# Down stage and last token tile of a Mamba-2, MLP and octonion feed-forward layer: where two splits are queued, how many tiles run ahead, and how the last tile is cut

**Profile.** One profiled execution on the slowest core, in us unless ns is written; L12 is line 12 of the kernel. 1 busy time (PEld: TensorE's weight loads), 2 busy tenths in 40 slices (PEclk: granted clock), 3 DMA queues, 4 the chain that ended last, 5 costly groups with the idle time before them and its releaser, 6 DMA issues.

```text
span 491.3 us, 6069 instructions
## 1 busy us (share of the span) xinstructions
PE 473.3 (96%) x2169; PEld 381.5 (78%) x2169; DVE 276.5 (56%) x418; ACT 172.9 (35%) x275; POOL 240.0 (49%) x228
## 2 busy tenths in 40 slices
PE   6999989999899999999999899999999999999995
PEld 5978866675578888888888688888788888888884
DVE  3787997689966972535546652234874212213443
ACT  6568656243222433352353422332024332331000
POOL 5423879678751658778878321232213334333010
PEclk9999999999999999999999999999999999999999
DMA  8320144001100101211211146772111120000111
GB/s 294 139 62 26 43 147 141 18 1 43 45 0 1 56 31 47 81 44 43 85 43 43 43 139 176 175 174 63 41 34 34 37 44 9 2 0 0 65 43 64
DMA packets 32473, 31.66 MB, mean 64 GB/s; under 512 B 15552, under 2 KB 25792, under 8 KB 32448
## 3 DMA queue, kind: packets, MB, share of 16 engines
q1 hardware_dynamic: 32448, 31.34, 21.2%
HBM read 27.06 MB, written 4.26 MB: 64 GB/s over the span
## 4 chain that ended last, share of the span: by engine, by line
PE 61%; issue 15%; POOL 12%; DVE 7%; ACT 3%; DMA 1%; SPq 0%; POOLq 0%; DVEq 0%; ACTq 0%
PE ps L906 10%; PE ps L908 10%; PE ps L907 10%; PE ps L1235 8%; PE ps L1234 8%; PE ps L1266 4%; PE ps L1264 4%; POOL QL L576 2%; POOL Q L566 2%; POOL Q L569 2%; DVE xn L1280 2%; POOL RH L468 1%; DVE yg L1434 1%; POOL Q L567 1%; PE ps L914 1%
## 5 line engine op out<-in xcount | busy, mean ns | idle before, releaser
L1234 PE MATMUL ps<-AH,GU 128*128 128x512 f32 (+1 forms) x184 | 69.7, 382 | 0.0
L1235 PE MATMUL ps<-AL,GU 128*128 128x512 f32 (+1 forms) x184 | 69.3, 380 | 0.0
L906 PE MATMUL ps<-AH,WH 128*128 128x512 f32 (+1 forms) x160 | 60.9, 381 | 0.9 <-DVE AL L334 0.9
L908 PE MATMUL ps<-AH,WL 128*128 128x512 f32 (+1 forms) x160 | 59.7, 373 | 0.0
L907 PE MATMUL ps<-AL,WH 128*128 128x512 f32 (+1 forms) x160 | 59.6, 373 | 0.0
L604 POOL TENSOR_TENSOR FL<-gbuf,FH 128x512 fp32r<-128x512 f32 x22 | 28.5, 1294 | 50.2 <-ACT FH L887 50.2
L1626 DVE SCALAR_TENSOR_TENSOR gbuf<-ps,oscale,gbuf 128x512 f32<-128x512 f32 x22 | 16.5, 751 | 55.9 <-PE ps L1235 55.9
L906 PE MATMUL ps<-WH,AH 128*128 128x512 f32 x112 | 43.8, 391 | 0.5 <-DVE AL L1575 0.5
L908 PE MATMUL ps<-WH,AL 128*128 128x512 f32 x112 | 43.6, 389 | 0.0
L907 PE MATMUL ps<-WL,AH 128*128 128x512 f32 x112 | 43.6, 389 | 0.0
L1575 DVE TENSOR_TENSOR AL<-hraw,AH 128x1024 fp32r<-128x1024 f32 x12 | 21.5, 1832 | 37.2 <-ACT AH L861 37.2
(11 more groups left out here) (201 smaller groups left out, 1079.4 us busy)
## 6 DMA issues: line engine op xcount, KB each, us to landing
wraw<-w_stream SPq DMA_DIRECT2D x25, 512.0 KB, 3.3
GU<-gu_table SPq DMA_DIRECT2D x64, 88.0 KB, 2.7
out<-xr SPq DMA_DIRECT2D x8, 256.0 KB, 2.0
xr<-x_rows SPq DMA_DIRECT2D x3, 512.0 KB, 6.5
oraw<-oct_raw SPq DMA_DIRECT2D x1, 1056.0 KB, 9.4
wraw<-w_out SPq DMA_DIRECT2D x2, 512.0 KB, 3.5
DN<-dn_table SPq DMA_DIRECT2D x32, 32.0 KB, 1.9
gu_table<-tpos SPq DMA_DIRECT2D x2, 352.0 KB, 4.0
```

The source lines that it names most:

```text
L906: pe.matmul(out_ap, sH, mH, start=start, stop=False)
L908: return pe.matmul(out_ap, sL, mH, start=False, stop=stop)
L1234: pe.matmul(bank, w, AH[:, t, tokens], start=t == 0, stop=False)
L1235: mm = pe.matmul(bank, w, AL[:, t, tokens], start=False, stop=t == KT - 1)
```

**Old kernel.**

| what | value |
| --- | --- |
| median time | 491.89 us |
| the profiled execution's own time | 493.04 us |
| its span | 491.3 us, 6069 instructions |
| TensorE busy | 473.3 us, 96% of the span |
| VectorE, ScalarE, GpSimd busy | 56%, 35%, 49% |
| mean granted TensorE clock | 0.995 of full speed |
| 128x512 matmul: one, and start to start | 0.39 us, 0.23 us |
| 128x256 matmul: one, and start to start | 0.28 us, 0.12 us |
| last matmul starts, ends | 485.34 us, 485.73 us |
| last normalisation starts, ends | 488.31 us, 488.86 us |
| stores of out, 256 KB each | 8, median 2.0 us from issue to landing |

**Computes.**

```python
h   = res + mamba2(rmsnorm(x, ln1_w), ...)            # Mamba-2 mixer
h2  = rmsnorm(h, ln2_w)
mlp = silu(h2 @ gate_w.T) * (h2 @ up_w.T) @ down_w.T  # inner width 1792
x   = _layernorm(x + (h + mlp))

# octonion linear: M = einsum('jik,jod->koid', S_OCT, ternary(W)); y = einsum('...id,koid->...ko', x, M)
hid = silu(oct_ternary_linear(x, w_gate)) * oct_ternary_linear(x, w_up)   # 8 x 170 wide
x   = _layernorm(x + oct_ternary_linear(hid, w_down))
```

**Change tried.** It has three parts. The two low halves that `shared_sums` made between u2 and u3 in the last gate pair are made after c21 (those of the last up pair stay). In the last two down blocks the second-to-last block is run for five token tiles instead of four before the last block starts. The last token tile of the octonion down product is computed as two groups of 256 columns in two PSUM banks; its residual add, moments, normalisation and store are each done in two halves, with one aggregate of the moments.

```diff
@@ sync
-            for n in range(TILES):
+            for n in range(TILES - 1):
                 sync.wait_ge(y_rows, n + 1)
                 sync.dma_start(out[tile(n), :], xr[:, n, :]).then_inc(y_out, 16)
-            sync.wait_ge(y_out, 16 * TILES)
+            for q in range(2):
+                cols = slice(q * D // 2, (q + 1) * D // 2)
+                sync.wait_ge(y_rows, TILES + q)
+                sync.dma_start(out[tile(TILES - 1), cols], xr[:, TILES - 1, cols]).then_inc(y_out, 16)
+            sync.wait_ge(y_out, 16 * (TILES + 1))
@@ tensor
-            for i in range(CPB):
+            AHEAD = CPB + 1
+            for i in range(AHEAD):
                 for e in range(2):
                     down(last - 1, 1, e, i)
...
-                if i >= CPB:
+                if i >= AHEAD:
                     for e in range(2):
                         down(last - 1, 1, e, i)
...
-                for m in range(OM):
-                    pe.matmul(ps[4 + i % 4][:, :].rearrange("p (k d) -> p k d", k=OCT), FH[:, m, tile(i)],
-                              DN[:, :, m, :], start=m == 0, stop=False)
-                    mm = pe.matmul(ps[4 + i % 4][:, :].rearrange("p (k d) -> p k d", k=OCT), FL[:, m, tile(i)],
-                                   DN[:, :, m, :], start=False, stop=m == OM - 1)
-                mm.then_inc(facc_ps, 1)
+                parts = 2 if i == TILES - 1 else 1
+                for q in range(parts):
+                    lo, hi = OCT * q // parts, OCT * (q + 1) // parts
+                    bank = ps[(4 + i % 4, 0)[q]][:, 0:OD * (hi - lo)].rearrange("p (k d) -> p k d", k=hi - lo)
+                    for m in range(OM):
+                        pe.matmul(bank, FH[:, m, tile(i)], DN[:, lo:hi, m, :], start=m == 0, stop=False)
+                        mm = pe.matmul(bank, FL[:, m, tile(i)], DN[:, lo:hi, m, :], start=False, stop=m == OM - 1)
+                    mm.then_inc(facc_ps, 1)
@@ vector
             def gate_pair(t, between=None):
                 p = pair_of(t, 0)
-                shared_sums(t, 0, between)
+                shared_sums(t, 0)
                 dve.wait_ge(p5_ps, p + 1)
                 dve.tensor_tensor(G[:, 1, 1, :], u3[:, :], ps[2][:, :], ALU.add).then_inc(c22_made, 1)
                 dve.wait_ge(p4_ps, p + 1)
                 dve.tensor_tensor(G[:, 1, 0, :], u3[:, :], ps[3][:, :], ALU.add).then_inc(c21_made, 1)
+                if between is not None:
+                    between()
                 dve.wait_ge(c12_ps, p + 1)
...
-            for i in range(TILES):
+            for i in range(TILES - 1):
                 dve.wait_ge(facc_ps, i + 1)
...
+            i = TILES - 1
+            for q in range(2):
+                cols = slice(q * D // 2, (q + 1) * D // 2)
+                dve.wait_ge(facc_ps, i + 1 + q)
+                link(dve.scalar_tensor_tensor(out=xr[:, i, cols], in0=ps[(7, 0)[q]][:, 0:D // 2], scalar=oscale[:, 2:3],
+                                              in1=xr[:, i, cols], op0=ALU.mult, op1=ALU.add))
+                link(dve.bn_stats(bn_last[:, q, :], xr[:, i, cols]))
+            link(dve.bn_aggr(mv[:, i % 2, :], bn_last[:, :, :]))
+            dve.tensor_scalar(veps[:, i % 2, :], mv[:, i % 2, 1:2], EPS, None, ALU.add).then_inc(var_ready[1], 1)
+            dve.wait_ge(rln_ready[1], i + 1)
+            for q in range(2):
+                cols = slice(q * D // 2, (q + 1) * D // 2)
+                dve.tensor_scalar(xr[:, i, cols], xr[:, i, cols], mv[:, i % 2, 0:1], rln[:, i % 2, 0:1],
+                                  ALU.subtract, ALU.mult).then_inc(y_rows, 1)
```

More of the change, by code:

```diff
@@ L101, in build @@
         asum = sb("asum", [P, 3])
-        sb("line_fill", [P, 8])
+        bn_last = sb("bn_last", [P, 2, 6])
+        sb("line_fill", [P, 24])
         AH = sb("AH", [P, KT, TOK], F32R)
```

**After the run.** Run time went down by 0.68%.

| | before | after |
| --- | --- | --- |
| median time | 493.23 us (7 runs, 491.50 to 493.99) | 489.95 us (7 runs, 488.51 to 490.14) |
| the profiled execution's own time | 493.04 us | 490.03 us |
| its span | 491.3 us | 488.3 us |
| TensorE busy | 473.3 us, 96% | 473.3 us, 97% |

The ratio of the times is 0.9932, with a 95% interval of 0.9914 to 0.9951: the change makes the kernel faster by 0.5 to 0.9%. The kernel before was timed again beside the new one, and its median over all seven runs is 493.23 us; over the first three it was 491.89 us. In the later series of the experiments the kernel before gave 492.31 us over 31 runs (491.35 to 495.25); the ratios of the experiments are to that series.

What follows compares the result with a forecast made beforehand. The prediction took TensorE, busy for 96% of the span, to bound the kernel. Its terms summed as 491.9 - 2.0 (c22 gap) - 0.7 (last low half) - 0.5 (last tile) = 488.7 us, with a range of 487.9 to 490.0.

Steps and rivals of the forecast that it cites:

- TensorE's stream sets the time: Whole kernel: TensorE is busy 96% of the span, so only its gaps and what follows its last matmul can be gained.
- Gap for c22: Before the last product of the last gate pair TensorE waits for c22, 271.83 to 273.98; closing it gains 2.0 us.
- The moved halves: After c21 the two low halves take 1.29 us, GpSimd having no work there, and delay u2 within some tenths of slack.
- The way to a slower kernel: Halves still take 4.00 us, TensorE waits 2.3 us for u2; with later tile 0 and second store, 492.8 us; slower 0.02.
- Wait for the last low half: TensorE's 0.51 us wait, 0.7 with slow restart, is covered by six more matmuls (1.36 us) ahead of it: gain 0.7.
- Last tile in halves: Last tile of the octonion down product: dearer matmuls against a shorter end after the last one; gain 0.5 us.
- the product in narrower matmuls: The last tile costs 44 matmuls of 0.12 us instead of 22 of 0.23: plus 0.3 us.
- 0.1 sooner: In the last tile, the last matmul's end comes 0.1 us sooner.
- the saving behind the last matmul: Add and moments on half the columns take about half of 0.75 and 0.69: 0.7 us less, besides the earlier matmul end.
- The sum: Whole kernel: 491.9 - 2.0 - 0.7 - 0.5 = 488.7 us; chance 0.82 for faster by over 0.5%.

**Why the prediction was right, and where one term was not.**

The main cause of the gain is that TensorE no longer waits for c22 before the last product of the last gate pair. TensorE is busy for 96% of the span, and this was the larger of the two gaps that the change touches: with only the two low halves moved behind c21 the kernel took 0.9956 of the time before (interval 0.9933 to 0.9979), and the stretch from the last quads to the octonion gate shrank by 2.03 us, from 134.84 to 132.81. The whole change shortened the trace by 2.82 us behind the point where it begins to act.

- **TensorE's stream sets the time, so gaps in it are what can be gained.** Right. TensorE's busy time is 473.3 us before and after; behind 225 us it had two waits and now has none.
- **Gap for c22, 2.0 us.** Right: 2.03 us. The term was read from start to start (2.15 us from matmul to matmul, less a step of 0.23, plus 0.11 for the slow restart); the wait that the profile lists is only 1.8 us.
- **The moved halves take 1.29 us and leave some tenths of slack before u2, the next VectorE sum that TensorE needs.** Right in the duration, 1.29 us, and no wait came; the slack was larger, about 0.8 us. The prediction took the duration from GpSimd being idle by then, but did not say that GpSimd was the reason for the old 4.00 us. A run shows it: with GpSimd's operations cut to a sixteenth and the halves left where they were, they took 1.30 us and the gap closed as well (2.02 us less). VectorE's subtraction reads two operands from SBUF; each of the two ended 0.54 to 0.56 us after the GpSimd operation that was running when it started. The Trainium skill, on the page "SBUF — State Buffer", section "SBUF: two separate sides", says that VectorE with two SBUF inputs and a GpSimd operation that reads SBUF share a port pair as an exclusive lock, held for a whole instruction, while the other fully blocks. The trace agrees: 1.75 and 2.33 us beside GpSimd, 1.29 us for both without it.
- **The way to a slower kernel, a wait of about 2.3 us for u2.** It did not come, but its mechanism is real: with the VectorE work at the new place made 2.6 us longer, TensorE waited for u2 and 1.84 us were lost. With the slack of 0.8 us that this shows, halves of 4.00 us would have cost about 1.9 us, as an estimate, and not 2.3.
- **Wait for the last low half, 0.7 us.** Right: with only the second-to-last block run for five token tiles ahead, the same stretch shrank by 0.75 us, and the later finish of tile 0 held up nobody.
- **Last tile in halves, 0.5 us.** Wrong in size: it gives nothing, and this is the step that failed. With only the last tile computed and finished in halves, the distances behind the first octonion matmul add up to -0.05 us, and the ratio was 0.9982 (0.9963 to 1.0001). Two terms were off. The first is the product in narrower matmuls, put at 0.3 us: from its first matmul to the start of its last one it costs 0.39 us, which is 43 steps of 0.120 us less 21 of 0.227 us. Counted in whole steps, 44 against 22, the cost is 0.29 us, but then the shorter last matmul is already in it, and the prediction took that off once more as "0.1 sooner"; VectorE's add starts 0.38 us after the start of the last matmul in place of 0.42 us. Another 0.08 us come in the octonion gate and up products before it; their cause stays open (the four kernels that show them also share the new buffer for the moments). The second is the saving behind the last matmul, put at 0.8 us on the assumption that half the columns take half the time and that the cut normalisation and store cost nothing. The add takes 0.48 us for 256 columns and 0.75 us for 512, the moments 0.43 and 0.69 us, so the two save 0.54 us and not 0.7; two normalisations take 0.73 us and one takes 0.55. From the start of the last matmul to the end 0.50 us are saved. The Trainium skill, on the page "VectorE: DVE Perf Modes", section "The TRN2 errata — SBUF-src ops pay a fixed extra latency per instruction", gives (N+151)/0.96 ns for a float32 tensor_tensor add; as an estimate that is 0.42 us at 256 and 0.69 us at 512 columns. The moments here, another operation, took 0.43 and 0.69 us, so the same fixed part fits them.
- **The sum.** That the forecast difference of 3.2 us meets the difference of the medians, 3.28 us, is luck: the traces give 2.82 us for the change itself, 2.8 from the two gaps and nothing from the last tile, and the rest is scatter between executions. The time itself, 489.95 us, is above the forecast 488.7 us mainly because the forecast stood on three runs with a median of 491.89 us, where seven gave 493.23 us; it lies 0.05 us inside the upper end of the range, 490.0 us, and the runs of the changed kernel spread from 488.51 to 490.14 us.

**What to carry to other kernels.**

When an elementwise operation with two SBUF operands takes several times its usual duration, look at what GpSimd runs beside it before reordering: here either moving the operation by 4 us or relieving GpSimd removed the same 2.0 us. Where one engine's stream sets the time, size a gap from start to start and not by the listed wait (2.0 against 1.8 us, 0.75 against 0.5 us). Before cutting a last tile in two, read the fixed part of each operation: halving the columns saved 0.26 to 0.27 us of 0.69 and 0.75, and the extra matmuls and the second normalisation took it back. Such savings of some tenths could not be read from the times here, only from distances inside the traces.

**What the runs showed of the hardware.**

- VectorE and GpSimd did not slow each other in proportion, they took turns: VectorE's subtractions ended 0.56 and 0.54 us after GpSimd's operations (undisturbed, two take 1.29 us), and GpSimd's second operation took 2.30 us in place of 1.84.
- Matmuls of 256 columns start every 0.12 us and those of 512 every 0.227 us: two halves cost 0.013 us more than a whole one, 0.29 us for 22 pairs. The 0.39 us from first to last start are this and the 0.107 us by which the last step is shorter.
- After a listed wait of 1.76 us TensorE's first matmul took 0.50 us and the next one started 0.34 us behind it, after one of 0.51 us 0.47 and 0.31 us, in place of 0.39 and 0.23 us; the mean granted clock was 1.00 in the 2 us from 274 and from 345 us.
- Executions of these kernels reach the same place (the u2 sum) between 227.7 and 229.4 us, and from there on equal code repeats within 0.1 us (B: 82.02 in four kernels, 82.09 to 82.10 in the others). In the stretch from 30 to 40 us the mean granted TensorE clock was 0.83 of full speed in six of the eight profiles, the two before and after among them, and 1.00 in two. What differs between executions lies ahead of the change; its cause was not tried.
